# Sigmoids, magnitudes, row sums and the byte pass placed anew in an eight-core AdaLN feed-forward kernel with an exact recurrence

**Profiler page.** The page is one execution under the profiler, slowest core; times in us unless marked ns, Lnnn a source line. Parts: engine busy times, 40 slices in busy tenths (PEclk is TensorE's granted clock), DMA queues, the critical chain, the costliest instruction groups (busy, mean ns, idle before and its releaser), DMA issues. The chain is left out here.

```text
span 481.2 us, 4559 instructions; the slowest of 8 cores (477.4 to 481.2 us)
## 1 busy us (share of the span) xinstructions
PE 317.8 (66%) x1417; PEld 231.0 (48%) x1417; DVE 428.5 (89%) x661; ACT 385.3 (80%) x765; POOL 76.7 (16%) x47
## 2 busy tenths in 40 slices
PE   2937775775853856956947956948838913689904
PEld 2836664665642643643633643744624701455404
DVE  8998798899998997599999899999979776699995
ACT  6677588598799597898997898998797987766930
POOL 0152130140113160140140140140110110000000
PEclk9986795885986597987986987976977976679965
DMA  7300000000000000000000000000000000000000
GB/s 200 137 1 1 0 1 0 0 2 1 1 0 0 0 2 1 0 0 1 1 0 0 2 0 1 1 1 0 1 1 1 1 0 0 22 0 1 0 0 22
DMA packets 2041, 4.86 MB, mean 10 GB/s; under 512 B 480, under 2 KB 1120, under 8 KB 1888
## 3 DMA queue, kind: packets, MB, share of 16 engines
q1 hardware_dynamic: 2016, 4.56, 3.3%
HBM read 4.30 MB, written 0.26 MB: 9 GB/s over the span
## 5 line engine op out<-in xcount | busy, mean ns | idle before, releaser
L552 ACT ACTIVATE x_links<-x_links 128x383 f32<-128x383 f32 x168 | 85.9, 542 | 0.0
L341 POOL TENSOR_SCALAR x_links<-x_links 128x1016 f32<-128x1016 f32 x22 | 37.5, 1704 | 292.8 <-DVE x_links L765 194.2
L775 DVE TENSOR_REDUCE h_sums<-h_links 128x8 f32<-128x3064 f32 x22 | 72.5, 3338 | 0.9 <-ACT h_links L539 0.9
L431 PE MATMUL side<-hs_all,wT 128*128 128x512 f32 x96 | 53.7, 680 | 28.3 <-ACT gate L585 26.6
L385 PE MATMUL x_prod<-x_diag,st_hh 128*128 128x256 f32 x88 | 40.0, 454 | 22.9 <-ACT x_grid_part L519 22.8
L765 DVE TENSOR_TENSOR_SCAN x_links<-keep,x_grid_part 128x1024 f32<-128x1024 f32 x22 | 50.3, 2286 | 0.2 <-ACT x_grid_part L519 0.2
L765 DVE TENSOR_TENSOR_SCAN h_links<-keep,h_grid_part 128x1024 f32<-128x1024 f32 x22 | 49.0, 2272 | 0.2
L526 ACT COPY x_links<-x_prod 128x512 f32<-128x512 f32 x44 | 37.6, 863 | 11.8 <-PE x_prod L385 11.0
L532 ACT ACTIVATE x_links<-x_links 128x512 int8<-128x512 uint8 x22 | 42.7, 1942 | 0.7
L371 PE MATMUL x_prod<-ones,bias_in 128*128 128x512 f32 x44 | 26.2, 594 | 23.2 <-DVE st_all L746 8.7
L585 ACT ACTIVATE gate<-side,scale 128x512 f32<-128x512 f32 x48 | 33.1, 707 | 10.0 <-PE side L431 9.7
(11 more groups left out here) (191 smaller groups left out, 934.0 us busy)
## 6 DMA issues: line engine op xcount, KB each, us to landing
hs_all<-in_xT_all SPq DMA_DIRECT2D x1, 2048.0 KB, 12.2
gate<-in_w_ffn SPq DMA_DIRECT2D x1, 576.0 KB, 13.2
gate<-in_x_rep SPq DMA_DIRECT2D x1, 352.0 KB, 3.5
gate<-in_wx_rep SPq DMA_DIRECT2D x1, 256.0 KB, 4.3
gate<-in_wh_rep SPq DMA_DIRECT2D x1, 256.0 KB, 5.1
xT_own<-in_xT_own SPq DMA_DIRECT2D x1, 256.0 KB, 13.4
x_own<-in_x_own SPq DMA_DIRECT2D x1, 256.0 KB, 2.7
out<-x_own SPq DMA_DIRECT2D x2, 128.0 KB, 1.7
```

What stands on the lines that cost most here:

```text
L341: nc.gpsimd.tensor_scalar(minus_slots(c)[:, rows, 0:P - 1], prefix_slots(c)[:, rows, 0:P - 1], -1.0, 1.0, ALU.mult, ALU.mult).then_inc(neg ...
L431: nc.tensor.matmul(side[n % SIDE_BANKS][:, :], wT[:, j, m, :], token_chunk(c), start=True, stop=True).then_inc(y_ready, 1)
L552: nc.scalar.activation(row, row, ACT.Copy, accum_out=sums[X][:, n:n + 1]).then_inc(x_rows_summed, 1)
L775: return v.tensor_reduce(sums[H][:, rows], links[H][:, rows, 0:CHAIN - 1], AX.X, ALU.add)
```

**Timings so far.**

| what | value |
|---|---|
| time, median of 3 runs | 484.81 us (484.31 to 485.09) |
| the profiled execution: its own time; span of its slowest core | 482.99 us; 481.2 us |
| spans of the cores | 477.4 to 481.2 us |
| VectorE (DVE) busy | 428.5 us, 89% of the span |
| ScalarE (ACT) busy | 385.3 us, 80% |
| TensorE (PE) busy; mean granted clock of the cores | 317.8 us, 66%; 0.794 to 0.815 |
| GpSimd (POOL) busy | 76.7 us, 16% |

**Task.**

```python
def step(prev_h, xw_t):                       # _L0_cond_ref, 32 steps over x (128, 32, 128)
    next_h = jnp.tanh(xw_t + prev_h @ Wh)     # xw = x @ Wx + b
    return (next_h, next_h)
...
def _L0_ffn_ref(x, w_gate, w_up, w_down):     # x: all hidden states; act_qdq: 16 bits, one scale per tensor
    x = act_qdq(x)
    up = act_qdq(x @ lpbq_dequant(w_up).T)    # weights: 4 bits, blocks of 32
    gate = act_qdq(x @ lpbq_dequant(w_gate).T)
    sig = fixed_qdq_u16(jax.nn.sigmoid(gate))
    gate = act_qdq(gate * sig)
    o = act_qdq(gate * up)
    return o @ lpbq_dequant(w_down).T
...
x = x + _L0_ffn_ref(_L0_cond_ref(x, cond_1024, Wx, Wh, b), w_gate, w_up, w_down)
```

**Patch.** In the last step's slots no gate tiles are made; they alternate with the first third's sigmoids after the step. Six of the eight magnitudes (early_magnitude) go to the first slots of steps 9 and 10. In five steps VectorE sums 2 or 3 of x's last rows in one instruction (fold_last_x). The second byte pass goes behind the last slots. In step 0 ScalarE sums x's late rows ahead of the grid copies, and VectorE makes H's weight parts ahead of x's first scan. The four unbias instructions go to the start of step 4. In feed_forward ScalarE takes the second third's magnitudes and the last rounding of the own gate values; VectorE's own sigmoid integers and their product go ahead of the last peak. gate_abs and x_grid_part have memory of their own.

```diff
         GATE_STEPS = (PEAK_STEP, PEAK_STEP + 1, PEAK_STEP + 2)
+        EARLY_MAGNITUDES = (range(0, 5), range(5, 6), range(6, NCH))
         TOKEN_PARTS = 4
...
         diag = [[sb(f"x_diag{i}", [P, G, OWN, K], F32R) for i in range(2)], [sb("h_diag", [P, G, OWN, K], F32R)]]
-        grid_part = [shared["x_grid_part"], sb("h_grid_part", [P, OWN, P])]
+        grid_part = [sb("x_grid_part", [P, OWN, P]), sb("h_grid_part", [P, OWN, P])]
         keep = sb("keep", [P, OWN // 2, P])
...
         ROWS_BESIDE_GRID = (0, 0, 1, 2, 4)
+        VECTOR_ROWS = {1: 2, 3: 3, 4: 2, 9: 3, 10: 2}
         X_ORDER = ((1, HALVES[0]), (0, HALVES[1]), (1, HALVES[1]))
...
                 elif t in GATE_STEPS:
-                    for n in gates_in_slot(t, slot):
-                        gate_tile(n)
+                    if slot == 0 and GATE_STEPS.index(t):
+                        for n in EARLY_MAGNITUDES[GATE_STEPS.index(t) - 1]:
+                            early_magnitude(n)
+                    if t < EXACT - 1:
+                        for n in gates_in_slot(t, slot):
+                            gate_tile(n)
                 else:
...
-                act.wait_ge(prefix_ready[X], PARTS * EXACT)
+            def early_magnitude(n):
+
+                act.wait_ge(gate_copied, n + 1)
+                s = slice(n * CH, (n + 1) * CH)
                 nc.scalar.activation(shared["gate_abs"][:, s], gate[:, s], ACT.Abs).then_inc(early_magnitudes, 1)
...
                     make_x_odd(0, 1)
+                    fold_x(0, OWN // 2, OWN)
                 if more_x:
...
                 side_work(t, slot)
-                fold_x(t, OWN // 2, OWN)
+                if t:
+                    fold_x(t, OWN // 2, OWN - VECTOR_ROWS.get(t, 0))
                 for part, half in X_ORDER:
...
                             (x_low if part else x_grid)(t + 1, g)
-                    if more_x and part:
-                        make_x_odd(t + 1, HALVES.index(half))
+                    if more_x and part and half == HALVES[0]:
+                        make_x_odd(t + 1, 0)
                 for slot in range(slot + 1, SLOTS_PER_STEP):
                     side_work(t, slot)
-            for n in range(NCH):
-                early_sigmoid(n)
+                if more_x:
+                    make_x_odd(t + 1, 1)
+                if t == EXACT - 1:
+                    late_gates = [n for slot in range(SLOTS_PER_STEP) for n in gates_in_slot(t, slot)]
+                    for n in range(NCH):
+                        early_sigmoid(n)
+                        if n < len(late_gates):
+                            gate_tile(late_gates[n])
+                    for n in EARLY_MAGNITUDES[2]:
+                        early_magnitude(n)
...
+            def fold_last_x(u, n):
+
+                dve.wait_ge(x_made_odd, PARTS * (u + 1))
+                dve.wait_ge(negated[X], PARTS * (u + 1))
+                v.tensor_reduce(sums[X][:, OWN - n:OWN], links[X][:, OWN - n:OWN, 0:CHAIN - 1], AX.X, ALU.add) \
+                    .then_inc(x_rows_summed, n)
+
             def add_bias(u):
...
                         state_peak(2 * t - 1)
-                elif t == FIRST_TILE_STEP:
-                    unbias_tokens(range(TOKEN_PARTS))
                 elif step_tiles(t - 1):
...
             for t in range(EXACT):
+                if t == FIRST_TILE_STEP:
+                    unbias_tokens(range(TOKEN_PARTS))
                 if t:
...
                 if t == 0:
+                    weight_parts(H)
                     dve.wait_ge(keep_ready, 1)
                     prefix_sums(X, 0, 0)
-                    weight_parts(H)
                 prefix_sums(X, t, 1)
...
                 weights_side(t)
+                if t in VECTOR_ROWS:
+                    fold_last_x(t, VECTOR_ROWS[t])
                 add_bias(t)
...
     SIGMOID_STEPS = (M - 1) * NCH // 2
+    MAGNITUDE_STEPS = NCH // 2
     with ExitStack() as ctx:
...
         own_y, own_y_copied = sem("own_y"), sem("own_y_copied")
-        sig_ready = sem("sig_ready")
+        sig_ready, magnitude_ready = sem("sig_ready"), sem("magnitude_ready")
         own_tokens_ready = sem("own_tokens_ready")
...
         own_sig, own_o = sem("own_sig"), sem("own_o")
+        own_products, own_gs_integers = sem("own_gs_products"), sem("own_gs_integers")
         down_ready, summed, stored = sem("down_ready"), sem("summed"), sem("stored")
...
+            def magnitude(n):
+                m, s = chunk(n)
+                nc.scalar.activation(gate_abs[m][:, s], gate[:, m, s], ACT.Abs).then_inc(magnitude_ready, 1)
+
             def upper(n):
...
                     sigmoid(NCH + 2 * i + 1)
+                    if i < MAGNITUDE_STEPS:
+                        magnitude(NCH + 2 * i)
+                        magnitude(NCH + 2 * i + 1)
                 else:
...
             own_values("up", UP)
+            act.wait_ge(own_products, 1)
+            nc.scalar.activation(own_int["gate"], flat(own["gate"][:, :, :]), ACT.Copy, scale=inv[:, GS:GS + 1]) \
+                .then_inc(own_gs_integers, 1)
...
                     dve.wait_ge(sig_ready, m * NCH)
+                if m == 1:
+                    dve.wait_ge(magnitude_ready, NCH)
                 op(v.tensor_scalar(sig_int[:, m, :], sig[m], 65536.0, 65535.0, ALU.mult, ALU.min))
...
             gate_sig(0)
-            for m in range(1, M):
-                magnitudes(m)
+            magnitudes(M - 1)
             for m in range(1, M):
...
+            def own_gate_sig():
+
+                dve.wait_ge(own_sig, 1)
+                op(v.tensor_scalar(own_int["sig"], own_values["sig"], 65536.0, 65535.0, ALU.mult, ALU.min))
+                dve.wait_ge(own_integers["gate"], 1)
+                v.tensor_tensor(own_values["gate"], own_int["gate"], own_int["sig"], ALU.mult).then_inc(own_products, 1)
+
             def gs_up(m):
+                op(v.tensor_scalar(gs_int[:, m, :], sig[m], inv[:, col(GS)], None, ALU.mult))
+                if m == M - 1:
+                    own_gate_sig()
                 dve.wait_ge(up_copied, (m + 1) * NCH)
-                op(v.tensor_scalar(gs_int[:, m, :], sig[m], inv[:, col(GS)], None, ALU.mult))
                 loose(v.tensor_tensor_reduce(out=sig[m], in0=up_abs[:, m, :], in1=gs_int[:, m, :], op0=ALU.mult,
...
             quantise_own(own_tokens, HS).then_inc(own_tokens_ready, 1)
-            for m in range(1, M):
-                gs_up(m)
+            gs_up(1)
+            gs_up(M - 1)
             settle()
...
-            dve.wait_ge(own_sig, 1)
-            op(v.tensor_scalar(own_int["sig"], own_values["sig"], 65536.0, 65535.0, ALU.mult, ALU.min))
-            dve.wait_ge(own_integers["gate"], 1)
-            op(v.tensor_tensor(own_values["gate"], own_int["gate"], own_int["sig"], ALU.mult))
-
-            op(v.tensor_scalar(own_values["gate"], own_values["gate"], inv[:, col(GS)], -QMAX - 1.0, ALU.mult, ALU.max))
-            op(v.tensor_scalar(own_int["gate"], own_values["gate"], QMAX, None, ALU.min))
+            dve.wait_ge(own_gs_integers, 1)
             dve.wait_ge(own_integers["up"], 1)
...
         shared["x_links"] = ctx.enter_context(nc.sbuf_tensor("x_links", [P, OWN * CHAIN], F32))
-        shared["x_grid_part"] = ctx.enter_context(nc.sbuf_tensor("x_grid_part", [P, OWN, P], F32))
-        shared["gate_abs"] = shared["x_grid_part"][:, :, :].rearrange("p n k -> p (n k)").bitcast(I16)[:, 0:T * P]
+        shared["gate_abs"] = ctx.enter_context(nc.sbuf_tensor("gate_abs0", [P, T * P], I16))[:, :]
         shared["sig"] = [shared["x_links"][:, 0:T * P]]
```

**Forecast.** Before the last barrier VectorE was taken to hold the path, with ScalarE close behind. The forecast was 484.8 - 8 (steps) - 5 (end of the last step) - 1 (feed-forward) = 470.8, with some slippage 471.5 us, range 466.5 to 477.5.

**Outcome.** The edit saved 3.3% of the run time.

The changed kernel took 468.81 us (median of 4 runs, 467.17 to 470.16) against 484.81 us before: 16.0 us less, ratio 0.967 with a 95% interval of 0.962 to 0.972. The kernel before ran once more beside it, in a slow execution of 495.30 us that is left out (with it the median of 4 is 484.95). The forecast was 471.5 us. The profiled execution took 470.16 us (before: 482.99), with a span of 468.4 us on its slowest core, 5; the spans were 463.1 to 468.4 us. So the two profiled executions differ by 12.8 us where the medians differ by 16.0: the one after was the slowest of its four, with cores 4 and 5 at a mean granted clock of 0.771 and 0.765.

A forecast was written before the change was run, and what follows sets the result against it.

The forecast's parts named there:

- The first steps: Steps 0 to 2: rows before grids saves 1.8 us and step 1's wait of 2.7, the byte pass step 2's 1.8.
- the byte pass: Behind the last slots: unblocks TensorE only where the plain recurrence runs through ScalarE, step 2's 1.8 us; nothing in steps 5-10.
- The feed-forward: After the barrier: VectorE sheds 3.5 and 2.0 us, ScalarE's chain of own steps grows by up to 2.8; 1 us gained.
- Rows on VectorE: Steps 1, 3, 4, 9, 10: x's row sums moved from ScalarE gain about 1.0, 0.6, 1.0, 1.5, 1.0 us.
- The unbias: Moved ahead of step 4's products: costs 2.5 us, as ScalarE, late in that step, starts later by it.
- The barrier: End of the last step: last row to barrier falls from 18.3 us to some 13, so 5 us gained.
- the steps: Recurrence steps, net: 1.8 + 2.7 + 1.8 + 5.1 - 2.5, 8.9 us, counted as 8.
- slippage: Some loss allowed for in the steps, taking the forecast from 470.8 to 471.5 us.

**Why the prediction was right, and where it missed.**

**The main cause.** The forecast was 13.3 us faster, and the kernel became 16.0 us faster. It became so because VectorE, which sets the pace, waits much less for ScalarE at two places: the waits for x's row sums fell from 12.5 to 2.2 us and the wait at the barrier from 8.3 to 2.5, as means over the cores. Two parts were measured alone on the kernel before. The first steps (step 0's row sums ahead of the grid copies, the byte pass behind the last slots) give 6.9 us. The end of the last step (gate tiles alternating with sigmoids, six magnitudes moved forward) gives 5.9 us. The feed-forward gives nothing (alone 485.16 us against 484.69). The remaining 3.2 us come from two or three row sums moved to VectorE in five steps, together with the four unbias instructions moved to the start of step 4.

These last two depend on each other. With all rows back on ScalarE the changed kernel takes 476.05 us instead of 468.81, 7.2 us more; with the unbias put back it takes 466.92, 1.9 less. Each was measured with the other in place, so the two numbers cannot be added to the rest: 6.9 + 5.9 + 7.2 - 1.9 is 18.1, not 16.0. At step 9's first products moving the unbias costs 4.0 us of lead where ScalarE sums all rows, and 1.8 where VectorE has them (0.9 without two cores that ran at a lower granted clock). The rows of steps 1, 3 and 4 give 3.0 us with the unbias in front of step 4, and 0.9 with it in its old place.

The waits for a step's first products were not shortened in total: 12.1 us before, 12.3 after. They went at steps 1 and 2 (from 4.1 to 0.4) and came at step 5 (from 1.3 to 4.5).

**The first steps** were forecast at 1.8 us in step 0, 2.7 at step 1's first products and 1.8 at step 2's, 6.3 in all. With these changes alone the traces show 1.9, 2.3 and 1.9 us over the cores, 0.7 more at step 1's row sums and 0.8 at step 2's. The 2.7 was read from one core; the mean wait there was 2.1. The forecast gave as the reason that the byte pass stands in TensorE's way only where the plain recurrence runs through ScalarE, in steps 0 to 2. The trace agrees with it in that nothing is gained or lost later: the lead is 7.2 to 7.5 us at the first products of every step from step 4 on, and 7.4 at the end. No run moved the byte pass alone, so its share of the early gain is not shown.

**Rows on VectorE** were forecast at 5.1 us, from 0.51 us a row on ScalarE, 0.42 on VectorE and the wait at each step. Step by step the sizes were nearly right (0.5, 1.3, 1.0, 1.5, 1.0 us for 1.0, 0.6, 1.0, 1.5, 1.0), but step 3's tanh also became shorter, by 1.2 us against the run with all rows on ScalarE, since it met a GpSimd instruction elsewhere. What the forecast had wrong is that it added this term and the unbias as if each had its size whatever the other did.

**The unbias** was forecast as a cost of 2.5 us at the start of step 4, against the rows' gain. It costs 2.5 us there, and step 5's first products show why part comes back: in its old place, behind step 4's scans, it was held up by GpSimd on 6 of 8 cores. The forecast read one core, the slowest, and that was one of the two where it was not. First core 5, then core 7 of the kernel before, at step 5:

```profile
196.93 2.35 DVE L264 TENSOR_TENSOR h_diag<-mask,h_prod 128x1024 fp32r<-128x1024 f32 x2 [0.59 <-PE h_prod L468]
```

```profile
200.23 2.35 DVE L264 TENSOR_TENSOR h_diag<-mask,h_prod 128x1024 fp32r<-128x1024 f32 x2 [4.72 <-PE h_prod L468]
```

On core 5 VectorE was late itself and waited 0.59 us, on core 7 it was on time and waited 4.72. In the changed kernel VectorE is on time on all cores. Six of them, at a granted clock of 0.90, wait 3.7 to 4.4 us; cores 4 and 5, at 0.72, wait 6.3. Core 5:

```profile
193.71 2.35 DVE L265 TENSOR_TENSOR h_diag<-mask,h_prod 128x1024 fp32r<-128x1024 f32 x2 [6.31 <-PE h_prod L470]
```

From step 4's first h_diag to step 5's it is 35.8 us before and 36.1 after, as a mean (35.5 on the six cores). So taking the stretched instructions out of step 4 bought next to nothing: it uncovered the wait for TensorE. The changed kernel had gained 3.0 us at step 4's xw and lost 3.3 from there to step 5's first products (2.7 on the six cores).

That the total was right is partly luck. The forecast for the rows of steps 1, 3 and 4 less the unbias was 2.6 - 2.5, 0.1 us. Against the first steps alone the changed kernel has 0.9 us less lead at step 9's first products, and the same lead without cores 4 and 5. Two terms that each depended on the other, and a tanh that the forecast did not look at, came out near that sum. The rows of steps 9 and 10 gave 2.1 us for 2.5.

**The barrier** was forecast at 5 us, from 18.3 us down to "some 13". The mean over the cores went from 18.3 to 12.5 us.

**The feed-forward** was forecast at 1 us, since ScalarE's longer chain would take back most of the 5.5 us that VectorE sheds. Alone, the change in the feed-forward moved the time by nothing (interval of the ratio 0.9982 to 1.0023), with new waits of 0.8, 2.4, 1.4 and 2.2 us on VectorE. The mechanism was right, and the term 1 us too large. TensorE's clock has a part in it: the core with a granted clock of 0.87 in ten microseconds of that stage took 66.3 us for it, six of those with 0.54 to 0.81 took 69.2 to 69.4 and one 71.4, while before it was 68.2 to 69.7.

The total: 8 for the steps, 5 for the barrier and 1 for the feed-forward stand against 8.4, 5.8 and 0.1 us of mean lead in the two profiled executions, 14.3 us. The medians are 16.0 us apart; the profiled execution after was the slowest of its four (470.16 us, the fastest 467.17). The 0.7 us allowed for slippage was not needed.

**What to carry to other kernels.**

List the idle time of the engine that sets the pace by who ended it, and look in the other engine's program for work ahead of that releaser that nobody waits for; moving such work behind it, or into that engine's own idle place, brought 12.8 of the 16.0 us here (6.9 in the first steps and 5.9 at the end of the last one, each measured alone). Work taken off one engine is only worth what the receiving engine has free in the same stretch: the 5.5 us taken off VectorE in the feed-forward came back as waits for the engine that got them. Two changes to the same step are sized together: the moved unbias cost 4.0 us without the rows on VectorE and at most 1.8 with them. And read several cores before sizing a wait: two cores in eight had a step 5 that looked different from the rest, and it was one of these, the slowest, that was read.

**What the runs showed of the hardware.**

VectorE and GpSimd stopped each other, for about as long as an instruction of the other took. In the kernel before, core 5, the four unbias instructions (128x1024, f32, one input; ns min/median/max) and GpSimd's timeline at the same time:

```profile
L929 DVE TENSOR_SCALAR hs_all<-hs_all x4: 667/1370/4117, 170.0 to 176.6; 128x1024 f32<-128x1024 f32 x4
```

```profile
170.12 1.92 POOL L341 TENSOR_SCALAR x_links<-x_links 128x1016 f32<-128x1016 f32 x1 [7.21 <-DVE h_links L765]
171.99 4.10 POOL L264 TENSOR_TENSOR x_diag<-mask,x_piece 128x2048 fp32r<-128x2048 f32 x1
```

One of the four took 4.12 us: it started 0.5 us after GpSimd's x_diag and ended 0.5 us after it, and the group took 7.3 instead of 2.5 us. On cores 1 and 7 of the same kernel the two met as well, but it was GpSimd that was held: VectorE's four were even at 0.69 us (core 7: from 171.7 to 174.2 us), and GpSimd's x_links of 1.6 us took 3.8:

```profile
171.85 3.80 POOL L341 TENSOR_SCALAR x_links<-x_links 128x1016 f32<-128x1016 f32 x1 [7.19 <-DVE h_links L765]
```

On all three of these cores VectorE's first began 0.17 us before GpSimd's x_links. On core 5 GpSimd went on after that first one, on cores 1 and 7 only after the fourth; what decides between the two is not shown. In the changed kernel, where GpSimd idles at that place, they are even (core 5):

```profile
L955 DVE TENSOR_SCALAR hs_all<-hs_all x4: 685/686/686, 151.3 to 153.1; 128x1024 f32<-128x1024 f32 x4
```

The Trainium skill, "SBUF — State Buffer", section "Who interferes with whom", says that the pair of ports that VectorE shares with GpSimd goes to whoever issues first, for the whole instruction, and that tensor_scalar in a two-port mode contends for it, as does a VectorE instruction with two inputs in SBUF against a GpSimd instruction that reads SBUF. The trace of core 5 agrees: VectorE's 0.69 us became 4.12 behind GpSimd's x_diag of 4.10, which had begun first. On core 7 the order does not explain it all: GpSimd's x_links began before VectorE's second instruction and still ended 1.5 us after the fourth.

The same in step 3's tanh, where x_diag runs late behind a cross-partition maximum: on core 0 of the kernel before, an instruction with two inputs that takes 0.55 us took 3.95; in the changed kernel a scan of 1.26 us took 3.32 at the same GpSimd instruction.

```profile
149.43 3.95 DVE L830 TENSOR_TENSOR terms<-v_split,sq_split 128x352 f32<-128x352 f32 x1
153.66 0.55 DVE L830 TENSOR_TENSOR terms<-v_split,sq_split 128x352 f32<-128x352 f32 x1
```

```profile
143.96 3.32 DVE L868 TENSOR_TENSOR_SCAN fma<-factor,addend 128x528 f32<-128x528 f32 x1
```

Which instruction is met differs from kernel to kernel and from core to core, and step 3's tanh with it: before it took 13.5 us on six cores and 12.1 on two, in the changed kernel 12.1 to 12.6 on all, in the run with all rows on ScalarE 13.5 on all. No run took this meeting away altogether; what that would bring is open.
